# Expert rows scaled and summed by an accumulating indirect store, and W2's two parts side by side

**Trace summary.** One profiled execution on the slowest core, in us unless ns is written; L12 is line 12 of the kernel. 1 busy time (PEld: TensorE's weight loads), 2 busy tenths in 40 slices (PEclk: granted clock), 3 DMA queues, 4 the chain that ended last, 5 costly groups with the idle time before them and its releaser, 6 DMA issues. The chain is left out here.

```text
span 1110.4 us, 22270 instructions
## 1 busy us (share of the span) xinstructions
PE 1055.9 (95%) x7543; PEld 984.9 (89%) x7543; DVE 872.3 (79%) x2261; ACT 549.9 (50%) x1218; POOL 211.2 (19%) x265
## 2 busy tenths in 40 slices
PE   7999999999999999999649999999999999999868
PEld 7888888888888888887549999999999999999858
DVE  6988888877777777676538888888888888888568
ACT  3444444434434444444216656666665665665334
POOL 1001111111111111101201222212222212212270
PEclk9999999999999999999869999999999999999979
DMA  3212111110111101001667676676676676676566
GB/s 94 76 49 67 58 59 58 45 53 24 53 48 39 39 29 44 29 21 39 153 138 248 220 243 223 217 247 223 216 248 225 215 245 226 208 245 233 171 227 228
DMA packets 117344, 153.33 MB, mean 138 GB/s; under 512 B 14941, under 2 KB 99103, under 8 KB 117281
## 3 DMA queue, kind: packets, MB, share of 16 engines
q1 hardware_dynamic: 110464, 135.71, 38.1%
q0 software_dynamic: 6816, 16.83, 4.2%
HBM read 123.85 MB, written 30.49 MB: 139 GB/s over the span
## 5 line engine op out<-in xcount | busy, mean ns | idle before, releaser
L1092 ACT ACTIVATE mid<-ps_h,b1s 128x256 f32<-128x256 f32 x312 | 132.2, 481 | 167.9 <-PE ps_h L41 163.4
L1058 POOL DMA_INDIRECT expert_rows<-esb,eidx x78 | 77.6, 995 | 364.5 <-DVE esb L1207 343.4
L533 ACT ACTIVATE scores<-scores,negm 128x512 f32<-128x512 f32 (+2 forms) x144 | 98.8, 687 | 80.6 <-DVE negm L816 80.6
L1193 DVE CAST midTh<-mid 128x512 fp32r<-128x512 f32 x156 | 72.2, 463 | 54.7 <-ACT mid L1092 54.7
L810 DVE CUSTOM_DVE_ANT_0 scores<-ps_s,causal 128x512 f32<-128x512 f32 (+2 forms) x144 | 92.8, 645 | 27.2 <-PE ps_s L41 17.4
L1195 DVE TENSOR_TENSOR midTl<-mid,midTh 128x512 fp32r<-128x512 f32 x156 | 109.6, 702 | 5.3
L486 POOL DMA_INDIRECT routed_rows<-trow,slot x64 | 62.8, 981 | 237.6 <-DVE slot L896 211.0
L696 PE MATMUL ps_o<-V,PT0h 128*128 128x512 f32 x272 | 102.7, 410 | 2.2 <-DVE PT0l L823 2.2
L696 PE MATMUL ps_o<-V,PT1h 128*128 128x512 f32 x256 | 97.3, 412 | 0.3 <-DVE PT1l L823 0.2
L39 PE MATMUL ps_e<-w20h,midTh 128*128 128x256 f32 x320 | 92.0, 288 | 0.0
L39 PE MATMUL ps_h<-xrTh,w10h 128*128 128x256 f32 x320 | 90.6, 283 | 1.4 <-DVE xrTl L1186 1.4
(11 more groups left out here) (237 smaller groups left out, 3330.7 us busy)
## 6 DMA issues: line engine op xcount, KB each, us to landing
scores<-in_L_ffn_W_dram SPq DMA_DIRECT2D x40, 1024.0 KB, 7.3
w1r<-in_L_ffn_W_dram SPq DMA_DIRECT2D x19, 1024.0 KB, 5.0
w2r<-in_L_ffn_W_dram SPq DMA_DIRECT2D x19, 1024.0 KB, 7.4
xr<-routed_rows SPq DMA_DIRECT2D x39, 257.0 KB, 2.8
yt<-expert_rows SPq DMA_DIRECT2D x16, 512.0 KB, 5.3
b2s<-in_L_ffn_b_dram SPq DMA_DIRECT2D x39, 128.0 KB, 3.1
xn<-in_L_attn_x_dram SPq DMA_DIRECT2D x16, 256.0 KB, 2.9
xres<-in_L_attn_x_dram SPq DMA_DIRECT2D x32, 128.0 KB, 2.6
```

Source lines behind the costliest of these rows:

```text
L533: nc.scalar.activation(p, p, ACT.Exp, bias=negm[:, i:i + 1], scale=SCALE, accum_out=lsum[:, i, c:c + 1]).then_inc(exp_done, 1)
L1058: pool.indirect_dma_start(yk, bass.IndirectOffsetOnAxis(ap=eidx[p][:, s:s + 1], axis=0), esb[p][:, s, :], None, bounds_check=K2 * S - 1, o ...
L1092: r = nc.scalar.activation(mid[:, h, :], ps_h[q % 2][:, k * TS:(k + 1) * TS], ACT.Relu, bias=b1s[p][:, h:h + 1])
L1193: dve.tensor_copy(midT[0][:, at, :], mid[:, at, :]).then_inc(mid_hi, 1)
```

**Timings so far.**

| | before |
|---|---|
| time, median of three runs | 1112.51 us (1110.07 to 1112.74) |
| the profiled execution's time | 1112.23 us |
| its span | 1110.4 us |
| TensorE busy, 0 to 550 us (attention) | 531.22 us |
| TensorE busy, 575 to 1060 us (experts) | 474.20 us |
| VectorE and ScalarE busy, 575 to 1060 us | 405.17 and 296.68 us |
| DMA share and rate, 550 to 575 us | 0.76, 136 GB/s |
| first instructions of the second and third stage | 576.25 us and 1060.22 us |
| matmul starts in the attention: 512 wide, then 256 wide | 482.52, 482.75; 482.87, 483.11; 483.23, 483.46; next at 483.58 us |
| matmul starts in the experts: 256 wide | 745.11, 745.23, 745.35 us |

**Reference program.**

```python
def attn(x, Qw, Kw, Vw):                       # x is (1, 4096, 256)
    Q = x @ Qw
    K = x @ Kw
    V = x @ Vw
    scores = jnp.einsum('bqd,bkd->bqk', Q, K) / jnp.sqrt(256.) + causal_mask
    return jnp.einsum('bqk,bkd->bqd', jax.nn.softmax(scores, axis=-1), V)

def ffn(x, W_in, b_in, W_gate, b_gate, W1, b1, W2, b2, W_out, b_out):
    t = (x @ W_in + b_in).reshape(4096, 256)
    probs = jax.nn.softmax(t @ W_gate + b_gate, axis=-1)      # 8 experts
    topv, topi = jax.lax.top_k(probs, 2)
    topv = topv / jnp.sum(topv, axis=-1, keepdims=True)
    route = jnp.zeros_like(probs).at[jnp.arange(4096)[:, None], topi].set(topv)
    mid = jax.nn.relu(jnp.einsum('nd,edh->neh', t, W1) + b1)  # 1024 wide
    eout = jnp.einsum('neh,ehd->ned', mid, W2) + b2
    moe_out = jnp.einsum('ne,ned->nd', route, eout)
    return moe_out @ W_out + b_out

x = x + attn(layernorm(x), Qw, Kw, Vw)
out = x + ffn(layernorm(x), W_in, b_in, W_gate, b_gate, W1, b1, W2, b2, W_out, b_out)
```

**Patch.** The table's rows get a second extra column, the token's weight, and their row number is now the token's. A buffer of one row per token (and 384 rows for padding) is filled with zeros during the attention, from an SBUF row that is read over and over. In the expert stage VectorE adds the two halves of a wide PSUM result, ScalarE multiplies by the weight, and GpSimd's indirect store adds into the buffer; each tile's store waits until the one before has landed, and the next tile's row numbers and weights are copied ahead of the store. W2's high and low parts lie side by side, so that one matmul of 512 columns takes both. The residual and W_out are loaded by GpSimd's queue and the bias is added during the expert stage. The third stage loads one row per token and no longer weighs. Padding rows are now three distinct rows per partition, written as one piece. The row load of a tile is issued after its weight loads.

```diff
-    ROW = D + 1
-    NOWHERE = 1.0e6
+    ROW = D + 2
+    PADS = TS + P
...
-    yk = nc.dram_tensor("expert_rows", [K2 * S, D], F32).ap()
+    acc = nc.dram_tensor("expert_sum", [S + PADS, D], F32).ap()
...
+                        if i == 4:
+                            for at, n in ((0, S // P), (S, PADS // P)):
+                                sp.dma_start(acc[at:at + n * P, :].rearrange("(p a) d -> p a d", p=P),
+                                             trow[:, 0, 0, 0:D].unsqueeze(1).to_broadcast([P, n, D])).then_inc(acc_zeroed, 16)
...
+                        sp.wait_ge(pad_ready, 1)
                         sp.wait_ge(counted, 1)
                         for e in range(E):
                             r = sp.snap(sp.value_load(pad_row[0:1, e:e + 1], min_val=0,
                                                       max_val=E * REGION - TS - P))
                             sp.dma_start(xs[bass.ds(r, TS + P), :].rearrange("(p a) d -> p a d", p=P),
-                                         pad[:].unsqueeze(1).to_broadcast([P, TS // P + 1, ROW])).then_inc(padded, 16)
+                                         pad).then_inc(padded, 16)
 
                         sp.dma_start(xs[E * REGION:E * REGION + TS, :].rearrange("(p a) d -> p a d", p=P),
-                                     pad[:].unsqueeze(1).to_broadcast([P, TS // P, ROW])).then_inc(padded, 16)
+                                     pad[:, 0:TS // P, :]).then_inc(padded, 16)
...
-                pool.iota(target_i[:], pattern=[[2 * P, NT], [1, K2]], base=0,
-                          channel_multiplier=2).then_inc(consts, 1)
+                pool.iota(target_i[:], pattern=[[P, NT], [0, K2]], base=0,
+                          channel_multiplier=1).then_inc(consts, 1)
+                pool.iota(pad_i[:], pattern=[[1, PADS // P]], base=S, channel_multiplier=PADS // P)
                 pool.iota(base_i[:], pattern=[[REGION, E]], base=0, channel_multiplier=0).then_inc(consts, 1)
                 pool.iota(tau_i[:], pattern=[[1, NTILES]], base=0, channel_multiplier=0).then_inc(consts, 1)
                 pool.memset(b1_rows[:], 0.0)
-                link(pool.memset(pad[:], 0.0))
-                pool.memset(pad[:, D:ROW], NOWHERE).then_inc(consts, 1)
+                pool.memset(trow[:, 0, 0, 0:D], 0.0).then_inc(consts, 1)
...
+                        if u == NH - 2:
+                            pool.wait_ge(misc_full, job[("xT", NH - 1)] + 1)
+                            link(pool.memset(pad, 0.0))
+                            pool.tensor_copy(pad[:, :, D], pad_i[:]).then_inc(pad_ready, 1)
...
-                    elif it[0] == "place" and it[2] == 1:
+                    elif it[0] == "place" and it[2] == 2:
...
+                        if s == 0 and h == 0:
+                            dve.wait_ge(acc_zeroed, 32)
...
-                    elif kind == "place" and it[2] == 1:
+                    elif kind == "place" and it[2] == 2:
                         at = slots_of(it[1], NT)
...
+                        at = slots_of(u, NT)
                         dve.wait_ge(gate_exp, u + 1)
                         link(dve, dve.tensor_scalar(gs[:, at], ge[:, at], 1.0, None, ALU.add))
                         link(dve, dve.reciprocal(gr[:, at], gs[:, at]))
-                        dve.tensor_copy(route_w[:, tiles, 0], gr[:, at])
-                        link(dve, dve.tensor_tensor(route_w[:, tiles, 1], gr[:, at], ge[:, at], ALU.mult))
+                        dve.tensor_copy(trow[:, at, 0, D + 1], gr[:, at])
+                        dve.tensor_tensor(trow[:, at, 1, D + 1], gr[:, at], ge[:, at], ALU.mult)
...
-            w2 = [[sb(f"w2{p}{k}", [P, HC, D], F32R) for k in "hl"] for p in range(2)]
+            w2 = [sb(f"w2{p}", [P, HC, 2, D], F32R) for p in range(2)]
...
-                        sp.wait_ge(xt_full, done)
-                        sp.wait_ge(idx_done, done)
-                    sp.dma_start(xr[p][:], xs[bass.ds(r, TS), :].rearrange("(a q) d -> q a d", q=P))\
-                      .then_inc(in_x[p], 16)
...
                     if not head:
+                        sp.wait_ge(xt_full, done)
+                        sp.wait_ge(idx_done, done)
+                    sp.dma_start(xr[p][:], xs[bass.ds(r, TS), :].rearrange("(a q) d -> q a d", q=P))\
+                      .then_inc(in_x[p], 16)
...
-                sp.dma_start(wor[:], W_out.rearrange("(c p) n -> p c n", p=P)).then_inc(wo_in, 16)
-                sp.dma_start(bo[:], rows_bcast(b_out, P)).then_inc(wo_in, 16)
-                for g in range(NT // XG):
-                    sp.dma_start(xall[:, g * XG:(g + 1) * XG, :], x2d[g * XG * P:(g + 1) * XG * P, :].rearrange(
-                        "(t p) d -> p t d", p=P)).then_inc(xall_in, 16)
...
-                def store(t, p, head):
-
-                    if not head:
-                        pool.wait_ge(e_stored[p], 32 * half(t))
+                def rows_meta(t, p):
+
                     pool.wait_ge(in_x[p], 16 * (half(t) + 1))
+                    pool.tensor_copy(wrow[p][:], xr[p][:, :, D + 1])
                     pool.tensor_copy(eidx[p][:], xr[p][:, :, D]).then_inc(idx_done, 1)
+
+                def store(t, p):
+
+                    if t >= 1:
+                        pool.wait_ge(e_stored, 32 * t)
+                    if t < NTILES - 1:
+                        rows_meta(t + 1, 1 - p)
                     pool.wait_ge(idx_done, t + 1)
-                    pool.wait_ge(e_out, t + 1)
+                    pool.wait_ge(e_scaled, t + 1)
                     for s in range(2):
                         pool.indirect_dma_start(
-                            yk, bass.IndirectOffsetOnAxis(ap=eidx[p][:, s:s + 1], axis=0), esb[p][:, s, :], None,
-                            bounds_check=K2 * S - 1, oob_is_err=False).then_inc(e_stored[p], 16)
-
-
+                            acc, bass.IndirectOffsetOnAxis(ap=eidx[p][:, s:s + 1], axis=0), esb[p][:, s, :], None,
+                            bounds_check=S + PADS - 1, compute_op=ALU.add).then_inc(e_stored, 16)
+
+                def residual(t):
+
+                    if t == 2:
+                        pool.dma_start(wor[:], W_out.rearrange("(c p) n -> p c n", p=P)).then_inc(wo_in, 16)
+                        pool.dma_start(bo[:], rows_bcast(b_out, P)).then_inc(bo_in, 16)
+                    elif 3 <= t < 3 + NH // XG:
+                        g = t - 3
+                        pool.dma_start(xall[:, g * XG:(g + 1) * XG, :], x2d[g * XG * TS:(g + 1) * XG * TS, :].rearrange(
+                            "(h p t) d -> p h (t d)", p=P, t=2)).then_inc(xall_in[g], 16)
+                    elif 10 <= t < 10 + NH:
+                        h = t - 10
+                        if h == 0:
+                            pool.wait_ge(bo_in, 16)
+                        if h % XG == 0:
+                            pool.wait_ge(xall_in[h // XG], 16)
+                        xt = xall[:, h, :].rearrange("p (t d) -> p t d", d=D)
+                        pool.tensor_tensor(xt, xt, bo[:].unsqueeze(1).to_broadcast([P, 2, D]),
+                                           ALU.add).then_inc(xb_done, 1)
+
+                rows_meta(0, 0)
                 for t in range(NTILES):
-                    store(t, t % 2, t < 2)
-                for p in range(2):
-                    pool.wait_ge(e_stored[p], 32 * ((NTILES - p + 1) // 2))
+                    store(t, t % 2)
+                    residual(t)
+                pool.wait_ge(e_stored, 32 * NTILES)
...
+
+                    act.wait_ge(idx_done, t + 1)
+                    act.wait_ge(e_out, t + 1)
+                    for s in range(2):
+                        r = nc.scalar.activation(esb[p][:, s, :], esb[p][:, s, :], ACT.Copy, scale=wrow[p][:, s:s + 1])
+                    r.then_inc(e_scaled, 1)
...
+                    if not first:
+                        scale(t - 1, 1 - p)
                     if not last:
...
-                                last = mm3(pe, ps_e[p][s][:, 0:D], [m[:, h, s * P:(s + 1) * P] for m in midT],
-                                           [w[:, h, :] for w in w2[p]], h == 0, h == HC - 1)
+                                mh, ml = (m[:, h, s * P:(s + 1) * P] for m in midT)
+                                pe.matmul(ps_e[p][s][:], mh, w2[p][:, h].rearrange("q k d -> q (k d)"),
+                                          start=(h == 0), stop=False)
+                                last = pe.matmul(ps_e[p][s][:, 0:D], ml, w2[p][:, h, 0, :], start=False,
+                                                 stop=(h == HC - 1))
...
-                        dve.wait_ge(e_stored[p], 32 * half(t))
+                        dve.wait_ge(e_stored, 32 * (t - 1))
                     dve.wait_ge(e_full, t + 1)
                     for s in range(2):
                         r = dve.tensor_tensor(esb[p][:, s, :], ps_e[p][s][:, 0:D], b2s[p][:], ALU.add)
+                    r.then_inc(e_half, 1)
+                    dve.wait_ge(e_half, t + 1)
```

(137 more changed lines are left out.)

**Predicted.** The prediction took TensorE to set the pace in both long stages, with the change acting mostly at the seams. Its terms (minus 9, plus 3, minus 6, minus 4, plus 2, plus 9) sum to minus 5: 1107 us, range 1095 to 1121.

**Effect.** The edit hardly moved the run time (+0.47%).

| | before | after |
|---|---|---|
| time, median | 1112.19 us (6 runs) | 1115.87 us (6 runs, 1115.69 to 1118.78) |
| ratio to before | | 1.0047, 95% interval 1.0032 to 1.0063 |
| span of the profiled execution | 1110.4 us | 1116.8 us |
| last VectorE addition of the attention starts | 546.89 us | 551.72 us |
| second stage starts | 576.25 us | 572.68 us |

The kernel became slower, by 0.47% going by the ratio and its interval; the medians of the table differ by 3.7 us, 0.33%. The profiled execution after took 1118.78 us, 2.9 us more than the median, so differences of the two traces add up to a little more than the difference of the medians. Stage by stage, the span of 6.4 us more is: attention plus 4.8, the passage into the second stage minus 8.4, second stage and passage into the third plus 18.5, third stage minus 8.5.

What follows compares the result with a forecast made beforehand.

Steps and rivals of the forecast that it cites:

- zeroing: Attention stage: 4.6 MB of zeros delay the attention-row store queued behind them, stalling VectorE, then TensorE; plus 9 us.
- the pads: Passage into the expert stage: padding as one contiguous piece per partition lets scatters go at about 558, not 566.7; minus 6 us.
- GpSimd's residual additions in the expert stage: Expert stage: adding the bias to the residual on GpSimd disturbs VectorE's two-operand work; plus 2 us.
- TensorE sets the pace throughout the expert stage: Premise for the expert stage: TensorE, busy for 474 of its 485 us, sets the pace.
- The last stage: Third stage: no weighing and 256 KB loads, 16 turns at 2.0 us; 41 us instead of 50, minus 9 us.
- The way out of the expert stage: Expert stage's end: two more VectorE additions, ScalarE's scaling and an add in memory before the last store lands; plus 3 us.
- W2 side by side: Expert stage: three matmul starts become a wide and a narrow one, 0.36 to 0.353 us, 624 times; minus 4 us.
- an accumulating store that sets the pace: Expert stage: stores landing in 8 us or more would set the tile's pace; about 1140 us at one more us per tile.

**Why the prediction was wrong.**

The forecast was 1107 us and faster; measured were 1115.87 us and slower, inside the range of 1095 to 1121 us but on the other side of no change. Five of its six terms were within 5 us of what was measured; one was off by a factor of ten, and it decides the sign. That the time still fell into the range is in part luck: zeroing cost 4 to 5 us less than forecast and the pads gave 2.4 us more, which hid part of that error.

**The main cause: GpSimd's residual additions in the expert stage cost about 20 us; the prediction gave them 2.** The step was "Residual additions on GpSimd disturb VectorE's two-operand work, plus 2". The disturbance was named rightly; its size was not, and with it failed the premise that TensorE sets the pace throughout the expert stage: in the tiles with these additions VectorE does (busy for 208.22 of 211 us). With only these 16 additions moved back into the last stage the kernel took 1096.21 us, 19.7 us less than after and 1.4% less than before. In each of the 16 tiles one of VectorE's W2 splits (the subtractions that give W2's low part), 0.68 us alone, took 2.8 us while GpSimd added. The prediction gave no working for its 2 us, which is about 0.1 us per tile. VectorE has no more than 0.88 us idle in a tile of 11.84 us once it makes two additions out of PSUM (measured with GpSimd's additions moved away). The sum can be tested in three kernels: 2.1 us more for the split less 0.88 us of slack is 1.2 us per tile, and the tiles took 13.10 us, 1.26 us above 11.84. With W2's parts apart again VectorE has 0.76 us less to do in a tile that is 0.10 us longer for TensorE, which leaves 0.4 us, and those tiles took 12.38 us, 0.44 above 11.94. With a plain store in place of the accumulating one the splits of a tile took 1.3 us more on average, which leaves 0.4 us, and the tiles took 12.3 us. So the three parts of the change work together: the additions block, the second VectorE addition had used up much of the idle time that would have hidden the block (before, VectorE was idle for 26.7 us between 720 and 929 us, 1.5 us per tile), and behind the accumulating store each block was longer.

The trace of before showed the slowing, though not its whole price. In its last stage GpSimd did these very additions while VectorE weighed, with two operands from SBUF; from its timeline, GpSimd and VectorE:

```profile
1060.32 22.09 POOL L1280 TENSOR_TENSOR xall<-xall,bo 128x512 f32<-128x512 f32 x16 [8.04 <-POOLq L948]
...
1064.99 5.29 DVE L1343 SCALAR_TENSOR_TENSOR moe<-yt,route_w,part 128x256 f32<-128x256 f32 x4 [4.03 <-ACT part L1291]
...
1100.29 0.87 DVE L1343 SCALAR_TENSOR_TENSOR moe<-yt,route_w,part 128x256 f32<-128x256 f32 x2
```

While GpSimd added, four weighings took 5.29 us and later pairs up to 2.95 us, 1.5 us for one; a pair took 0.87 us after the additions had ended, 0.47 us for one: about 1 us more for each. The prediction used this slowing for the gain of the last stage. In the new place, 1 us per tile against the 1.5 us of idle time less the second addition's 0.76 us makes some 4 us for 16 tiles (an estimate): a warning, but not 20 us. That one addition costs a split 2.1 us is seen only in the kernel after.

The Trainium skill, "SBUF — State Buffer", section "Who interferes with whom", states that a VectorE instruction with two SBUF inputs contends with a GpSimd instruction that reads SBUF. The trace agrees: the W2 split reads two SBUF operands and its longest took 2806 ns, while VectorE's splits in the last stage, which read one operand from PSUM, kept 0.68 to 0.69 us beside the same additions (run with the additions moved back). The same page, section "SBUF: two separate sides", calls the shared pair of ports an exclusive lock, which whichever of the two instructions starts first holds for its whole length. Here the long split ended 0.56 us after the addition in each of the 16 tiles, and the three others began after the addition's end and took 0.68 us. But by the records, which are rough for GpSimd, the long split had begun 0.37 to 0.39 us ahead of the addition, so this trace does not show that the first to start keeps the ports.

**The other terms.**
- The last stage was to lose 9 us and lost 8.5 (50.2 to 41.7 us). Inside, two errors cancelled: the first transposes came 7.2 us after the stage's start, not 5, behind the 7.11 us of the `keep_warm` matmuls, and the turns took 1.87 us, not 2.0.
- The way out of the expert stage was to grow by 3 us. From the first addition of the last tile's result to the third stage it grew from 11.8 to 13.7 us, by 1.9.
- The pads were to give 6 us. The passage from the last addition of the attention to the second stage shrank from 29.4 to 21.0 us, by 8.4: the last scatter no longer waits for pads but for its own row numbers, and starts at 563.02 instead of 566.65 us although the attention ended 4.8 us later.
- W2 side by side was to give 4 us. Tiles that TensorE limits take 11.84 instead of 11.94 us, 3.9 us over 39 tiles. Its second VectorE addition costs more than that in the 16 blocked tiles: with the parts apart the kernel took 9.3 us less. In the traces the second stage with its way out took 484.0 us before and 502.4 after, and 481.5 with GpSimd's additions moved back into the last stage: the additions account for 20.9 of these us, and the rest of the change makes the stage 2.4 us shorter.
- Zeroing was to cost 9 us. VectorE waited 4.05 us for the store behind the zeros, the attention ended 4.8 us later, and with the zeros in pieces the kernel took 4.2 us less. The rate was too low: 4.2 MB landed in 13.9 us, some 300 GB/s, not 245, at which all 4.6 MB take 15 us instead of 19.

**What the prediction named as the strongest way to a slower kernel, an accumulating store that sets the pace, did not happen.** The stores landed in 6.0 us, and in the 16 slow tiles GpSimd still waited 3.8 us per tile (60.9 us in 16) for ScalarE's scaled rows before it could store. (The 1140 us that the prediction gave for one more us per tile is low by its own sum: 39 tiles make 1146 us out of 1107.)

**What to carry to other kernels.**

When work is moved off a short stage into a long one's "idle" engine, look up in the trace what it did to its neighbours where it stood, and subtract the idle time that the neighbour has left in the new place, per tile; what is over is paid in every tile. The price can grow on the way: here an operation beside the additions took 1 us more in the old place and 2.1 us more in the new. Idle time is used up once: the second VectorE addition cost nothing in the tiles without GpSimd's additions, and nearly its whole 0.76 us in those with them. A large transfer that nobody waits for can still delay the small ones issued behind it in its queue; sent later and in pieces it cost nothing here.

**What the runs showed of the hardware that was not expected.**

An accumulating indirect store of 128 rows of 1 KB held GpSimd for at least 1.54 us per issue, a plain one for at least 0.97. Its landing took 6.0 us instead of the 3.0 of before, but a plain store in the same place took 5.2, and an accumulating one without the additions 4.9: most of this growth is not the accumulation, and what it is stays open. The record of GpSimd's next instruction overlaps that of the store's issue: the same addition took 1.85 us behind an accumulating store, 1.30 behind a plain one, and 1.28 in the last stage, where no store ran; but the 1.85 us begin 0.53 us before the issue ends, and only 1.32 us lie behind it. VectorE's split was held up all the same until 0.56 us after the addition's end, whichever of the two had begun first. Three pad rows per partition written as one piece of 3 KB landed in 3.1 us, as three pieces of 1 KB in 9.3 us; no run changed this alone.
